# Split weight load and product in the scan's steps, and products of zeros streamed by TensorE

### What does this kernel compute?

```python
# x: (8, 64, 128, 32), NHWC; gn: group norm with 32 groups of one channel each
def attention(X, Wq, bq, Wk, bk, Wv, bv):       # 3x3 convolutions, dilation 2, per row softmax over W
    q, k, v = (conv_same(X, w, b) for w, b in ((Wq, bq), (Wk, bk), (Wv, bv)))
    attn = softmax(einsum('bhqf,bhkf->bhqk', q, k), axis=-1)
    return einsum('bhqk,bhkf->bhqf', attn, v)

def scan(inputs, w, b):                          # 5 taps along H, one step per column, last column first
    def step(h, xcol):
        g = relu(conv_col(xcol + h) + b)
        return (g, g)
    xs = moveaxis(inputs, 2, 0)[::-1]            # 128 columns
    _, gs = lax.scan(step, zeros((B, H, C)), xs)
    return moveaxis(gs[::-1], 0, 2)

x = x + attention(gn(x), ...)
x = x + scan(gn(x), w, b)
```

### Which lines change?

In the scan `high_step` and `corrections` issue the load of the first high weights (`ldweights`) ahead of their wait for the state, and then a product without a load of its own (`with_loaded`); the second product is as before. `idle` puts one product of zeros, with weights already loaded, into columns of a bank that nobody reads and that no step uses then: 256 columns in each step from 5 to 123 between the products of the low weights and the wait for the low state, and 192 columns at the end of a step that has no fill passes left. The `keep_warm` stream reads a tile of zeros of its own (`blank`), and runs also at four places around the second gather: 2, 2, 6 and 11 products of 512 columns.

```diff
@@ -59,6 +59,9 @@
 HC = CH // 2
 
 WARM = (19, 4, 5)
+
+WARM_END = (2, 2, 6, 11)
+IDLE = (256, 192)
 BANK = HC * (LCOLS + COLS)
 SETS = 4
 SLOTS = CH // SETS
@@ -135,6 +138,7 @@
         sc2, bi2 = (affine[1][:, i:i + 1] for i in range(2))
         eps = sb("eps", [P, 1])
         preload = sb("preload", [P, 3])
+        blank = sb("blank", [P, 512], F16)
         w_scale = sb("w_scale", [P, 1])
         wm = sb("wm", [P, 6])
         bqk = sb("bqk", [P, 1])
@@ -712,6 +716,7 @@
             nc.vector.memset(eps[:], EPS).then_inc(eps_ok, 1)
             for s in range(4):
                 nc.vector.memset(xl[s][:], 0.0).then_inc(xl_zero, 1)
+            nc.vector.memset(blank[:], 0.0).then_inc(xl_zero, 1)
             nc.vector.memset(own[:], 0.0).then_inc(own_ok, 1)
             dve.wait_ge(own_ok, 1)
             for r in range(R):
@@ -991,10 +996,10 @@
                                  parts[which][:].rearrange("p r s -> p (r s)"), start=True, stop=True).then_inc(gn_rows, 1)
 
 
-            def keep_warm(count):
+            def keep_warm(count, bank=0):
+                to = (ps_s[:, 0].rearrange("p t w -> p (t w)"), ps_qk[:])[bank]
                 for _ in range(count):
-                    nc.tensor.matmul(ps_s[:, 0].rearrange("p t w -> p (t w)"), xl[3][:, 0, 0:P], xl[3][:, :, 0:W],
-                                     start=True, stop=True)
+                    nc.tensor.matmul(to, blank[:, 0:P], blank[:], start=True, stop=True)
 
 
             def conv_qk(g, s, between=None):
@@ -1129,7 +1134,7 @@
                                                on[s][:, R * t:R * t + R, :].rearrange("p r f -> p (r f)"), ident[:])
                 last.then_inc(t_mm, 1)
 
-            pe.wait_ge(xl_zero, 4)
+            pe.wait_ge(xl_zero, 5)
             keep_warm(WARM[0])
             pe.wait_ge(consts, 1)
             gather(0)
@@ -1176,15 +1181,20 @@
             conv_v(NG - 1, (NG - 1) % 4)
             to_rows(NG - 3, 1)
             values(NG - 2, 0)
+            pe.wait_ge(exp_done, NG)
+            keep_warm(WARM_END[0], 1)
             to_rows(NG - 2, 0)
             values(NG - 1, 1)
+            keep_warm(WARM_END[1], 1)
             pe.wait_ge(resid, NG - 1)
             for t, (ready, full, to, done) in enumerate(((norm_first, 1, ps_x[:, 0:W], t_first),
                                                          (norm_done, NG, ps_s[:, 0, 0, :], t_mm))):
                 pe.wait_ge(ready, full)
                 nc.tensor.transpose(to, on[1][:, R * t:R * t + R, :].rearrange("p r f -> p (r f)"), ident[:]).then_inc(done, 1)
+            keep_warm(WARM_END[2], 1)
             pe.wait_ge(resid, NG)
             gather(1)
+            keep_warm(WARM_END[3], 1)
 
 
             pe.wait_ge(scan_w_ok, 1)
@@ -1244,6 +1254,21 @@
                                           skip_group_check=True)
                 return mm
 
+
+            def with_loaded(to, lhsT, rhs):
+                return pe.add_instruction(mybir.InstMatmult(
+                    start_tensor_calc=False, stop_tensor_calc=False, ldweights=False, tile_size=(P, P), tile_position=(0, 0),
+                    bass_skip_group_check=True, name=nc.get_next_instruction_name(), engine=pe.engine,
+                    ins=[pe.lower_ap(rhs), pe.lower_ap(lhsT)], outs=[pe.lower_ap(to)]))
+
+
+            def idle(n, lhsT, count):
+                if n < 5 or n >= W - SETS:
+                    return
+                ending = n % CH >= CH - SETS
+                bank = bank_sets[(n // CH + ending) % 2][(n if ending else n + 2) % SETS]
+                with_loaded(bank[:, 256:256 + count], lhsT, blank[:, 0:count])
+
             def hi_window(n):
                 s = n // 2 % 2
                 return gl_hi[:, s] if n % 2 == 0 else gr_hi[:, s]
@@ -1253,13 +1278,22 @@
 
 
             def corrections(n):
+                width = width_of(n)
                 products_of(n, wsl, hi_window(n - 1), False)
+                idle(n, wsl[:, 1, :], IDLE[0])
+                nc.tensor.ldweights(wsh[:, 0, :])
                 pe.wait_ge(lo_state, n)
-                products_of(n, wsh, lo_window(n - 1), True).then_inc(l_mm, 1)
+                with_loaded(acc(n), wsh[:, 0, :], lo_window(n - 1)[:, 0:width])
+                nc.tensor.matmul(acc(n), wsh[:, 1, :], lo_window(n - 1)[:, 1:1 + width], start=False, stop=True,
+                                 skip_group_check=True).then_inc(l_mm, 1)
 
             def high_step(n):
+                width = width_of(n)
+                nc.tensor.ldweights(wsh[:, 0, :])
                 pe.wait_ge(hi_state, n)
-                products_of(n, wsh, hi_window(n - 1), False).then_inc(h_mm, 1)
+                with_loaded(acc(n), wsh[:, 0, :], hi_window(n - 1)[:, 0:width])
+                nc.tensor.matmul(acc(n), wsh[:, 1, :], hi_window(n - 1)[:, 1:1 + width], start=False, stop=False,
+                                 skip_group_check=True).then_inc(h_mm, 1)
 
             whole(fill_high(0, 0)).then_inc(first_high, 1)
             whole(fill_high(0, 1))
@@ -1283,7 +1317,10 @@
 
                 high_step(n)
                 corrections(n - 1)
-                for _ in range(3):
+                if next(passes, None) is None:
+                    idle(n, wsh[:, 1, :], IDLE[1])
+                else:
+                    next(passes, None)
                     next(passes, None)
             corrections(W - 1)
 
```

### What did one profiled run look like?

The page is one execution under the profiler, slowest core; times in us unless marked ns, Lnnn a source line. Parts: engine busy times, 40 slices in busy tenths (PEclk is TensorE's granted clock), DMA queues, the critical chain, the costliest instruction groups (busy, mean ns, idle before and its releaser), DMA issues.

```text
span 134.7 us, 4574 instructions; the slowest of 8 cores (132.3 to 134.7 us)
## 1 busy us (share of the span) xinstructions
PE 117.2 (87%) x1847; PEld 83.4 (62%) x1847; DVE 98.8 (73%) x406; ACT 89.3 (66%) x169; POOL 44.9 (33%) x81
## 2 busy tenths in 40 slices
PE   3948996999999998973299889999999999999981
PEld 1413552776867857862177678686777868777660
DVE  6868678287998899878665667777777777777762
ACT  4008697799998859990299979796958759332000
POOL 6912849307803306970141131313112121300200
PEclk9997799999999999998555555555555555555555
DMA  3989301211111111100000001010101010010101
GB/s 125 189 279 335 134 19 54 69 44 33 30 55 43 30 53 39 34 0 5 0 0 2 5 0 45 7 38 0 40 5 43 5 43 0 5 40 5 40 0 40
DMA packets 5544, 6.51 MB, mean 48 GB/s; under 512 B 1138, under 2 KB 3892, under 8 KB 5524
## 3 DMA queue, kind: packets, MB, share of 16 engines
q1 hardware_dynamic: 5332, 6.04, 14.9%
q0 software_dynamic: 192, 0.20, 0.5%
HBM read 3.57 MB, written 1.08 MB: 35 GB/s over the span
## 4 chain that ended last, share of the span: by engine, by line
PE 69%; DVE 9%; DMA 6%; ACT 6%; issue 4%; POOL 3%; SPq 1%; DVEq 0%; ACTq 0%; POOLq 0%
PE ps_qk L1027 9%; PE ps_s L1243 7%; PE ps_t L1243 7%; PE ps_v L984 5%; PE ps_v L1243 5%; PE ps_o L1243 4%; PE ps_qk L1243 4%; DMA xo<-x_rows 4%; PE ps_x L1243 4%; PE ps_t L1094 3%; PE ps_o L984 3%; DMA qq<-qkl 2%; PE ps_s L1196 2%; PE ps_t L1196 2%; PE ps_t L1083 2%
## 5 line engine op out<-in xcount | busy, mean ns | idle before, releaser
L383 POOL TENSOR_TENSOR qkl<-qk,qq 128x512 f16<-128x512 f32 x8 | 9.4, 1170 | 19.6 <-ACT qk L522 11.6
L861 DVE TENSOR_REDUCE nmax<-ps_s 128x8 bf16<-128x1024 f32 x8 | 9.7, 1217 | 3.3 <-PE ps_s L1055 3.3
L621 ACT ACTIVATE res<-xo,wtb 64x128 f32<-64x128 f32 x16 | 8.1, 509 | 5.6 <-POOL og L453 5.5
L996 PE MATMUL ps_s<-xl 128*128 128x512 f16 x28 | 8.9, 479 | 2.1 <-DVE xl L714 2.1
L591 ACT ACTIVATE xlh<-xo,affine 64x128 f16<-64x128 f32 x15 | 9.1, 604 | 1.4 <-DVE affine L710 1.1
L453 POOL TENSOR_TENSOR og<-og,res 128x264 f32<-128x264 f32 x7 | 5.2, 740 | 13.1 <-ACT og L632 13.0
L536 ACT ACTIVATE gst<-gst,eps 128x1 f32<-128x1 f32 x2 | 0.6, 294 | 13.0 <-DVE gst L686 13.0
L443 POOL TENSOR_TENSOR xrl<-xr,xrh 128x128 f16<-128x128 f32 x7 | 2.9, 419 | 17.8 <-ACT xr L591 17.8
L591 ACT ACTIVATE xl<-xo,affine 64x128 f32<-64x128 f32 x14 | 8.4, 601 | 0.2
L521 ACT ACTIVATE kk<-ps_qk,bqk,scales 128x512 f16<-128x512 f32 x7 | 5.5, 781 | 4.2 <-PE ps_qk L1027 3.6
L446 POOL TENSOR_TENSOR xll<-xl,xlh 128x136 f16<-128x136 f32 x7 | 3.1, 441 | 14.4 <-ACT xl L591 14.4
(11 more groups left out here) (306 smaller groups left out, 451.4 us busy)
## 6 DMA issues: line engine op xcount, KB each, us to landing
raw<-x_taps SPq DMA_DIRECT2D x8, 256.0 KB, 8.6
out<-og SPq DMA_DIRECT2D x8, 132.0 KB, 1.8
xo<-x_rows SPq DMA_DIRECT2D x3, 256.0 KB, 3.0
kk<-kk SPq DMA_DIRECT2D x16, 32.0 KB, 1.9
qq<-qkl SPq DMA_DIRECT2D x16, 32.0 KB, 1.9
kl<-qkl SPq DMA_DIRECT2D x10, 32.0 KB, 1.9
wtb<-w_conv SPq DMA_DIRECT2D x1, 289.0 KB, 6.7
xo<-x_rows SPq DMA_DIRECT2D x2, 128.0 KB, 6.0
```

The source lines that it names most:

```text
L383: nc.gpsimd.tensor_tensor(qkl[s][:], qk[s % 2][:], qq[s][:], ALU.subtract).then_inc(qkl_done, 1)
L621: nc.scalar.activation(late[to, :, t0:t0 + COLS], columns(frm, chunk, 1), ACT.Identity, bias=bv[frm])
L861: nc.vector.tensor_reduce(nmax[s][:], ps_s[:], AX_X, ALU.max, negate=True).then_inc(max_done, 1)
L996: nc.tensor.matmul(ps_s[:, 0].rearrange("p t w -> p (t w)"), xl[3][:, 0, 0:P], xl[3][:, :, 0:W], start=True, stop=True)
```

### How long did it take before?

| | |
|---|---|
| time, median of 3 runs | 135.41 us (135.33 to 135.62) |
| the profiled execution, slowest core | 134.7 us span (cores 132.3 to 134.7 us) |
| busy share PE / PEld / DVE / ACT / POOL | 87% / 62% / 73% / 66% / 33% |
| chain that ended last, by engine | PE 69%, DVE 9%, DMA 6%, ACT 6% |
| granted TensorE clock, mean over the span | 0.722 on the slowest core, 0.731 and 0.732 on the dies |

### What was predicted before the run?

The prediction took the scan's recurrence of TensorE's products and VectorE's rounding as the bound. 9 to 10 us from 125 steps and another 1 us from opening and gather made 135.4 - 10.9 = 124.5 us, range 121 to 130.

### Did it help?

Faster: a run takes 2.6% less time than it did.

The kernel after the change took 132.31 us (131.74 to 132.75, 4 runs) against 135.51 us before, measured beside it: a ratio of 0.9738, 95% interval 0.9687 to 0.979. It is faster, by 3.2 us where 10.9 had been forecast, and outside the range of 121 to 130 us. The clock did what was hoped; the step of the scan did not.

A forecast was written before the change was run, and what follows sets the result against it.

The forecast's parts named there:

- the scan's recurrence is the bound: Scan: TensorE's two products, then VectorE's rounding, 127 times, bind the kernel; one step lasts 0.49 us.
- the floor of 0.40 us: Scan step: VectorE's two operations of 0.18 us each, with short gaps, let no step fall below about 0.40 us.
- the clock comes up, and the zero products fit at full clock: Scan: zero products may bring 2.4 GHz, the least certain point; 256 and 192 columns take 0.11 and 0.08 us, within pauses.
- The streams around the gather: Around the second gather: the streams of zero products lie in waits.
- the length of the pair of products at full clock: Scan step: from the weight load to VectorE's start, 0.19 us in place of 0.26, by load and clock together.
- The load's term: Scan step: the first weights' load leaves the path, saving some 0.03 to 0.05 us per step at half clock.
- The clock's term: Scan step: at 2.4 GHz the pair of products shortens too; 33 columns take 178 ns, two of 16 took 0.22 us.
- a step of 0.42 to 0.43 us: Scan: one step falls from 0.49 us to this length.
- The sum: Scan: 0.07 to 0.08 us saved per step in 125 steps was put at 9 to 10 us.
- one more microsecond from the gather and the scan's opening: Scan's opening and gather: running now at full clock, they give another 1 us.
- the prediction's way to a slower kernel: Scan: clock stays 0.50, zero products overrun pauses, delaying high products about 0.1 us in 125 steps: 148 us; slower overall 0.11.

### Why was the prediction right in direction and wrong in size?

The scan is a chain of 127 turns between two products of TensorE and one operation of VectorE. How one turn was shortened, by medians of eight cores over 32 steps, with the kernel's time and its ratio to the kernel before that ran beside it:

| | clock in the scan | one step, us | time, us | ratio |
|---|---|---|---|---|
| before | 0.50 | 0.4953 | 135.27 (135.51 beside the change as it is) | |
| load ahead of the wait, no zero products | 0.50 | 0.4695 | 132.52 | 0.9801 |
| zero products, load behind the wait | 1.00 | 0.4833 | 134.26 | 0.9925 |
| both, the change as it is | 1.00 after the opening | 0.4656 | 132.31 | 0.9738 |
| both, zero products half as long | mostly 0.50 | 0.4702 | 132.68 | 0.9815 |

**The main cause: the load taken out of the wait.** Alone, at half clock, it shortens the step by 0.026 us and the kernel from 135.27 to 132.52 us, 2.75 us where the whole change gained 3.2 (135.51 to 132.31). The zero products with their doubled clock add 0.004 us a step on top of it (0.4695 to 0.4656). In the times of the two kernels that addition is not resolved, as the intervals of their ratios to the kernel before overlap (0.976 to 0.9843 and 0.9687 to 0.979). The step is read from one trace of each kernel: by core it is 0.469 to 0.471 us in the one and 0.465 to 0.466 in the other, so the two don't overlap.

**Right but for a few steps: the scan's recurrence is the bound.** Neither the zero products nor VectorE's second operation set the pace, so the floor of 0.40 us that the prediction drew from VectorE's two operations was never reached. Steps without zero products at full clock took 0.465 us (two in 0.93), and with the low state's products and VectorE's operation left out the step stayed at 0.464 us. The largest exceptions are steps in which a fill pass of the next chunk stands ahead of the high products on TensorE and waits for ScalarE. One is in every kernel, from high state 8 to 9; on core 0 before, and on core 6 after:

```profile
70.40 0.24 PE L1196 MATMUL ps_v<-xlh,wsh 128*128 128x64 f16 x1 [0.19 <-ACT xl L591]
```
```profile
70.58 0.21 PE L1206 MATMUL ps_v<-xlh,wsh 128*128 128x64 f16 x1 [0.50 <-ACT xl L595]
```

That step took 0.875 us before, 1.02 with the load ahead of the wait alone and 1.15 with the change (medians of the cores): the sooner the scan comes to it, the longer it waits. A second one, from high state 22 to 23, took 0.49 us before and 0.765 with the load ahead of the wait alone. So the gain per step can't be multiplied by all the steps.

**Right: the clock comes up, and the zero products fit at full clock.** The clock was 0.50 from 90 to 100 us before, and is 1.00 now, with products of 256 and 192 columns of zeros per step. With 128 and 96 columns it was 0.50 for most of the scan, and in the stretches where it stood at 1.00 a step took 0.463 us, only 0.002 less than with the long ones. The streams around the gather delayed nothing, as forecast: the last statistics ahead of it came at 62.09 us before and at 62.14 after (medians of the cores).

**Wrong: the length of the pair of products at full clock.** The prediction put the way from the load to VectorE's start at 0.19 us in place of 0.26: 0.03 to 0.05 us less for the load, and the rest for the faster clock. It is 0.234 us. The load's term was near: 0.026 us a step at half clock. The clock's term failed: on top of the load it gives 0.004 us, and 0.012 where the load stays behind the wait. That made a step of 0.42 to 0.43 us, where 0.466 was measured, and 9 to 10 us in 125 steps, where the stretch from the first to the last high state shrank from 62.99 to 59.96 us, 3.03 us. The sum had a slip of its own: 0.49 less 0.42 to 0.43 is 0.06 to 0.07 us, which makes 7.5 to 8.8 us in 125 steps and not 9 to 10; that accounts for a bit over 1 us of a miss of 7.7. The groups by form, from 100 to 115 us, show why the clock gave so little. The product of the high weights with the high state before, then with the load ahead of the wait and no zero products, at half clock, then after the change at full clock (count, busy us, mean ns):

```profile
L1243 PE MATMUL ps_s<-gl_hi,wsh 128*128 128x16 f16 x8 | 0.9, 186 | 0.0
```
```profile
L1259 PE MATMUL ps_x<-gl_hi,wsh 128*128 128x16 f16 x4 | 0.7, 172 | 0.1
L1294 PE MATMUL ps_s<-gl_hi,wsh 128*128 128x16 f16 x5 | 0.9, 177 | 0.0
```
```profile
L1259 PE MATMUL ps_x<-gl_hi,wsh 128*128 128x16 f16 x4 | 0.7, 171 | 0.0
L1295 PE MATMUL ps_s<-gl_hi,wsh 128*128 128x16 f16 x4 | 0.7, 170 | 0.0
```

A product of 16 or 17 columns is nearly all fixed latency here. At half clock the first of a pair (L1259, its weights loaded ahead) takes 169 to 176 ns over all such groups and the second (with a load of its own behind the first product) 174 to 178; at full clock both take 169 to 171. The end of a product is modelled in the profile, but VectorE's start bears it out: it came 0.239 us after the first product at half clock and 0.234 at full clock. So doubling the clock bought a few ns per product.

The prediction had seen a product of 33 columns at 178 ns at full clock and still let the pair of 16 come to 190 ns with its way to VectorE; 178 ns for one was already the sign that little was left. With the load behind the wait the records give 184 to 190 ns at half clock, and VectorE starts 0.260 us after the product; that these ten ns and more are the load, which the records show beginning 0.01 us ahead of the product, is likely and not shown by itself.

The Trainium skill, "TensorE: Matmul & The Clock Gate", section "Single matmul latency", gives (398 + N)/2.4 ns at full and (219 + N)/1.2 ns at half clock, an estimate of 173 and 196 ns for 16 columns. At full clock the trace agrees (169 to 171 ns); at half clock it shows 169 to 178 ns with the first load out of the wait and 184 to 190 with it behind, and the measurement decides. The rule's own message, a constant that hardly depends on the clock, holds even more strongly here.

**Wrong: one more microsecond from the gather and the scan's opening.** The stretch from the statistics to the first high state, with TensorE now at full clock, went from 3.95 to 3.68 us. These 0.27 us are gather's own pair of products, 0.69 us at a clock of 0.50 and 0.42 at 1.00; most of the rest is a chain of small VectorE operations that no clock of TensorE touches. Core 5 of the kernel before, whose clock was at 1.00 when its gather ran, took 3.68 us already:

```profile
62.07 0.69 PE L990 MATMUL ps_x<-parts,same 128*128 128x84 f32 x2 [1.46 <-DVE parts L679]
```
```profile
62.26 0.42 PE L990 MATMUL ps_x<-parts,same 128*128 128x84 f32 x2 [1.46 <-DVE parts L679]
```

The first line is core 0 before, the second core 5. The opening lost instead. High states 5 to 16 took 5.96 us before, 5.85 with the load ahead of the wait alone and 6.33 with the change. The windows of two cores of the kernel after tell where:

```profile
72.00:74.00 2.00, 2.00 (x41) 1.76 (x35) 1.37 (x8) 1.95 (x5) 0.00 (x0) 0.50 0.00 0
74.00:76.00 2.00, 2.00 (x38) 1.69 (x29) 1.36 (x8) 1.96 (x4) 0.42 (x1) 0.50 0.00 0
```
```profile
72.00:74.00 2.00, 2.00 (x46) 1.67 (x38) 1.56 (x9) 1.95 (x5) 0.00 (x0) 1.00 0.00 0
74.00:76.00 2.00, 2.00 (x39) 1.48 (x27) 1.51 (x10) 1.95 (x5) 0.42 (x1) 1.00 0.00 0
```

Core 5 (first) fell to half clock from about 71 to 77 us, core 6 (second) did not; the same 11 steps took 6.33 us on the one and 5.84 on the other. This is the prediction's way to a slower kernel, products of zeros overrunning the pauses at half clock, in small: VectorE's high states were 0.54 us apart there (72.17 to 72.71 us) with the long zero products, 0.47 in the same steps at half clock with those half as long, and 0.46 to 0.47 on core 6 at full clock: 0.07 us a step, where the prediction's way down had 0.1. It lasted some 6 us on core 5 and not the whole scan, since on every core the clock came back.

**Where the forecast gain went.** It was never there. Of the kernel's 3.3 us by the cores' medians (66.94 to 63.64 us, from the statistics to the last high state) taking the load out of the wait gives 2.69 (66.94 to 64.25). The zero products and the clock add 0.6: 0.27 around the gather and 0.75 in the rest of the scan, less 0.48 in the steps from 5 to 16 (medians of the parts, which sum to 0.54).

### What carries over to other kernels?

In a chain of small dependent products, look at what stands between the wait and the product: a weight load that doesn't depend on the awaited data belongs ahead of the wait, and was worth 0.026 us a turn here at half clock. Before work is added to lift TensorE's clock, read the duration of products of the chain's own width at both clocks; where it is nearly all fixed latency (169 to 178 against 169 to 171 ns), full clock gives little, 0.004 to 0.012 us a turn here, and filler that overruns its pause when the clock falls takes some of it back. In such a chain a low granted clock need cost little: the kernel at 0.50 through the scan came within 0.6 us of the one at 1.00 by the cores' traces, and their times don't tell them apart. And look for the turns of the chain that wait for another engine: there a faster chain only waits longer.

### What was not expected of the hardware?

With the load of the first weights out of the wait, a product of 16 or 17 columns takes 169 to 178 ns at 1.2 GHz and 169 to 171 at 2.4 GHz in the records, and the two of a pair start 0.02 to 0.03 us apart at either clock. A load behind the wait cost 0.026 us a step at half clock and 0.018 at full (0.4833 less 0.4656), though the product is recorded as starting only 0.01 to 0.02 us after the load; at half clock 0.021 us of it lie between the product and VectorE's start (0.260 less 0.239). In the same stretch of one run, with all cores running the same program, the clock fell on seven cores and held on core 6; why it did is open. Why the step of before was 0.005 us longer on three of the cores, all at a clock of 0.50, is open too.
